# Loads of units 3 to 7 issued from ScalarE's queue, stores left on SyncE's

### What does this kernel compute?

```python
x_cat = concatenate([x, x[:, :, :-1, :]], axis=2)          # rows wrap around
out = conv_general_dilated(x_cat, weight, (1, 1), 'VALID', feature_group_count=384)  # weight (384, 1, 56, 1)
# result
x + (conv(group_norm(x)) + bias)
```

### What does the change do?

SyncE issues the loads of units 0 to 2 first, and then all stores in the order of the passes. The halves of units 3 to 7 are issued by ScalarE, each at a place (pass, channel) of its program, on ScalarE's own queue; the waits of units 6 and 7 for the stores that free their buffer move with them.

```diff
+SP_LOADS = 3
+ACT_LOADS = {(0, 2): (3, 0), (0, 5): (3, 1), (0, 8): (4, 0), (0, 10): (4, 1), (1, 3): (5, 0), (1, 5): (5, 1),
+             (2, 11): (6, 0), (3, 4): (6, 1), (4, 6): (7, 0), (4, 9): (7, 1)}
...
         def _(sp):
             def load(n):
                 for h in range(HALVES):
-                    if n >= XS:
-
-                        sp.wait_ge(out_stored[n % XS][h], stored(n - XS, h))
                     sp.dma_start(half_of(n, h), x[n, :, h * FREE:(h + 1) * FREE]).then_inc(x_loaded[n % XS][h], 16)
...
-            for n in range(1, XS - 1):
+            for n in range(1, SP_LOADS):
                 load(n)
-            store(0)
-            load(XS - 1)
-            store(1)
-            for i in range(2, len(PASSES)):
-                n = PASSES[i][0] - 1 + XS
-                if n < UNITS:
-                    load(n)
+            for i in range(len(PASSES)):
                 store(i)
...
+            def load(n, h):
+
+                if n >= XS:
+
+                    act.wait_ge(out_stored[n % XS][h], stored(n - XS, h))
+                act.dma_start(half_of(n, h), x[n, :, h * FREE:(h + 1) * FREE]).then_inc(x_loaded[n % XS][h], 16)
+
...
                     for j in steps_due("root", (i, c)):
                         root(j)
+                    if (i, c) in ACT_LOADS:
+                        load(*ACT_LOADS[i, c])
                     normalize(batches_due("act", (i, c)))
```

### What does the profiler show before the change?

How to read it: one execution, slowest core, us unless ns; L and a number is a source line. 1 busy time by engine, 2 the same in 40 slices (tenths; PEclk the granted TensorE clock), 3 DMA queues, 4 the chain that set the end, 5 groups by cost and what they waited for, 6 DMA issues and landing times.

```text
span 141.4 us, 1421 instructions; the slowest of 8 cores (136.6 to 141.4 us)
## 1 busy us (share of the span) xinstructions
PE 114.0 (81%) x338; PEld 85.3 (60%) x338; DVE 99.6 (70%) x240; ACT 75.0 (53%) x134; POOL 85.9 (61%) x157
## 2 busy tenths in 40 slices
PE   0895819999979988947989599349999998999950
PEld 0432318889848656715666377214678886999950
DVE  0258779999998999649957994099977647555510
ACT  4283051495683795591498476904377376432240
POOL 0001060799886899884599499803778799562150
PEclk9999999999999999999999999975799999999555
DMA  4899999999999999999789999999999999999705
GB/s 51 213 257 252 269 258 268 268 285 265 265 268 258 275 294 246 228 274 328 240 210 280 420 258 252 237 316 404 354 350 344 344 325 349 325 325 344 255 36 170
DMA packets 4755, 38.76 MB, mean 274 GB/s; under 512 B 716, under 2 KB 828, under 8 KB 1500
## 3 DMA queue, kind: packets, MB, share of 16 engines
q1 hardware_dynamic: 4748, 38.68, 93.3%
HBM read 19.41 MB, written 19.27 MB: 273 GB/s over the span
## 4 chain that ended last, share of the span: by engine, by line
DMA 45%; PE 27%; DVE 18%; SPq 3%; POOL 2%; issue 1%; POOLq 0%; ACT 0%
DMA xt<-x 38%; PE conv L630 27%; DVE st L450 12%; DMA out<-xt 8%; DVE xt L486 4%; SPq L334 2%; POOL xt L414 1%; DVE xn L463 1%; POOL xn L407 1%; POOLq L175 0%; SPq L345 0%; ACT kept L562 0%; SPq L347 0%; SPq L346 0%; DVE msum L469 0%
## 5 line engine op out<-in xcount | busy, mean ns | idle before, releaser
L630 PE MATMUL conv<-xn,taps 112*112 112x448 f32 (+2 forms) x264 | 96.8, 521 | 12.3 <-DVE xt L486 8.9
L630 PEld LDWEIGHTS conv<-xn,taps 112*112 112x112 f32 x264 | 73.2, 324 | 29.0 <-DVE xt L486 13.2
L450 DVE BATCH_NORM_STATS2 st<-xt 112x6 f32<-112x336 f32 x128 | 55.8, 493 | 16.9 <-DMA xt<-x 16.9
L414 POOL TENSOR_TENSOR xt<-xt,kept 112x448 f32<-112x448 f32 (+2 forms) x63 | 54.7, 884 | 20.0 <-ACT kept L562 19.8
L562 ACT ACTIVATE kept<-conv,bias_and_sides 112x448 f32<-112x448 f32 (+2 forms) x63 | 32.4, 527 | 33.1 <-PE conv L630 32.5
L486 DVE SCALAR_TENSOR_TENSOR xt<-conv,bias_and_sides,xt 112x448 f32<-112x448 f32 (+2 forms) x69 | 37.8, 549 | 13.1 <-PE conv L630 11.3
L546 ACT ACTIVATE xn<-xt,shift,rstd 112x672 f32<-112x672 f32 x39 | 35.2, 939 | 7.5 <-POOL shift L397 7.5
L407 POOL TENSOR_SCALAR xn<-xt,rstd,shift 112x672 f32<-112x672 f32 x18 | 16.7, 933 | 0.3
L595 PE MATMUL conv<-xn 56*112 56x384 f32 x14 | 9.9, 871 | 4.2 <-DMA xn<-shifted_taps 4.2
L380 POOL TENSOR_TENSOR dev<-st,nmean 112x32 f32<-112x32 f32 (+1 forms) x9 | 2.4, 268 | 14.2 <-ACT nmean L532 14.1
L537 ACT ACTIVATE std<-var,eps 112x8 f32<-112x8 f32 (+1 forms) x9 | 2.7, 296 | 11.9 <-DVE var L474 11.9
(11 more groups left out here) (23 smaller groups left out, 24.9 us busy)
## 6 DMA issues: line engine op xcount, KB each, us to landing
out<-xt SPq DMA_DIRECT2D x15, 1176.0 KB, 14.8
xt<-x SPq DMA_DIRECT2D x14, 1176.0 KB, 24.9
xt<-x SPq DMA_DIRECT2D x4, 588.0 KB, 9.0
out<-xt SPq DMA_DIRECT2D x2, 588.0 KB, 5.1
xn<-shifted_taps SPq DMA_DIRECT2D x1, 84.0 KB
xn<-row_picks SPq DMA_DIRECT2D x1, 36.8 KB
bias_and_sides<-columns SPq DMA_DIRECT2D x1, 21.9 KB, 2.7
```

What stands on the lines that cost most here:

```text
L414: nc.gpsimd.tensor_tensor(cell, cell, kept_of(i, c), ALU.add).then_inc(pool_added, 1)
L450: ins = nc.vector.bn_stats(st[:, j % RS, k - first, :], row[:, s * STATS_ROW:(s + 1) * STATS_ROW])
L630: nc.tensor.matmul(bank(i, c), taps[:, u // PER_GROUP, :, c], channel_of(xn, u % NS, i, c), start=True, stop=True).then_inc(conv_ready, 1)
```

### How fast was the old version?

| what | before |
|---|---|
| time, median of 3 runs | 146.57 us (143.46 to 146.97) |
| span of the profiled execution, slowest core | 141.4 us (cores 136.6 to 141.4); no time of its own was recorded |
| TensorE busy | 114.0 us (81%) |
| VectorE busy | 99.6 us (70%) |
| GpSimd busy | 85.9 us (61%) |
| ScalarE busy | 75.0 us (53%) |
| bytes read and written | 19.41 MB and 19.27 MB |

### What was expected?

Nearly full DMA engines and a chain through load 7 and TensorE were taken as the bounds. The sum 3 + 1 - 1, about 3 us off 146.57, was put down as 143.3 us, range 138.5 to 148.5.

### Faster or slower?

Change in run time: +1.7%.

The change made the kernel slower: 147.08 us median (145.5 to 150.9, 20 runs) against 145.73 us (142.94 to 148.23, 20 runs) for the kernel before, ratio 1.0167 with a 95% interval of 1.012 to 1.0214, so 1.2 to 2.1% more time. The forecast was 143.3 us. The ratio is larger than the quotient of the two medians (1.009) because it leaves out slow executions, in which one die ran longer at a lower clock or the time lay over 1.5% above the kernel's fastest.

A forecast was written before the change was run, and what follows sets the result against it.

The forecast's parts named there:

- The limits: Whole span: DMA packets fill 93.3% of 141.4 us, beside a chain through load 7 (91.9 us) and 42 us of TensorE.
- The reordering of stores: SyncE's program: blocked 40.6 us by loads waiting for stores; after the change each store leaves when its pass is done.
- The step that failed: Load 7, issued by ScalarE at 78 to 80 us: first half expected at about 88 to 89 us, minus 3 us.
- Mixing reads and writes: DMA engines: loads alone show 265 GB/s, stores alone 344, takeover slices 420 and 404; if mixing helps, minus 2 us more.
- Loads 4 and 5 late by 2 us: Loads sharing with stores may land 2 us later, and VectorE waits for them in its stats; 1 us in the sum.
- The way to slower that was named: VectorE's wait before 62.2 us grows 5 us or more behind loads 4 and 5: 150 us; over 2% slower 0.18.

### Why was the prediction wrong?

**Main cause.** Before the change SyncE stood still in front of load 7 and could not issue the store of unit 2, so the first half of load 7 had only the second half of the store of unit 1 beside it. On ScalarE's queue it shares the DMA engines with the store of unit 2 as well: 14.9 us from issue to landing instead of 8.8 (medians of the cores). With the store of unit 2 held until load 7 was in, and nothing else altered, it took 8.8 us again and the time fell from 147.08 to 142.77 us, while two other edits that left this sharing as it was (the loads of units 3 to 5 issued later; the second half of load 7 issued where ScalarE needn't stand still) took 146.79 and 146.53 us. With load 7 alone moved to ScalarE's queue the kernel took 151.49 us against 145.13; with the store of unit 2 held as well it took 147.75, though ScalarE stood still for a store nearly as long in both (7.4 and 6.8 us).

**The limits: right for the kernel before, but for one link.** The prediction said that full DMA engines and a chain through load 7 and some 42 us of TensorE set the end. The end followed load 7's first half by 49.4 us in the medians of both kernels. The chain was given with VectorE up to 71.6 us in front of the store of unit 1. On that core, core 6, unit 1 was complete at 59.4 us (the prediction itself said about 57), and on the other seven cores the profile's chain runs through the store of unit 0, for which SyncE waited (on core 1 up to 69.6 us). After the change the chain is no longer load 7's alone: ScalarE's stop lies beside it, and on one of the eight cores the chain doesn't contain load 7.

**The reordering of stores: right.** It said that SyncE would no longer be held up and stores would leave when ready. The store of unit 1 was issued at 62.8 us instead of 69.8, that of unit 2 at 74.0 instead of 86.4.

**The step that failed: load 7's first half at 88 to 89 us, 3 us gained.** Its issue came even earlier than estimated, 75.5 us instead of 78 to 80. But the way from there was taken as about 9 to 10 us, though the same sentence said that the load shares the engines with the store of unit 2. It took 14.9 us. The issue won 6.8 us, the sharing lost 6.1, and the first half landed at 91.3 us as before; the second came 1.6 us later (96.7). On the slowest core of the profiled execution they came at 95.2 and 100.5 us, and its chain, which ended last, runs through the second: 144.1 us instead of 141.4. The price could be estimated beforehand from the rate of the slices with loads alone, 265 GB/s: a half of 1176 KB takes about 4.5 us at it, so each half of a store whose bytes go out beside the load adds up to 4.5 us, and the store of unit 2 has two. The Trainium skill, page "DMA: Bandwidth & Descriptors", section "Queues, rings and completion order", says that every DMA engine goes round robin between the queues that have work, packet by packet. The nearly doubled time of the load beside that store (8.49 to 16.30 us on core 1 with only this load moved) agrees with it.

**Mixing reads and writes, priced at 2 us and entered in the sum as 1 without a reason: the rate rose, but it won nothing.** On core 1, 292 and 293 GB/s between 45 and 75 us stand against 271 and 259. It isn't a larger share of stores, which alone run faster: the stores' queue moved 1.84 MB in that stretch, where before two halves of a store, 2.4 MB, went out in it. The surplus was spent on stores that nothing waited for, and the DMA share of the last full window fell from 0.87 to 0.78. A better rate shortens the kernel only where the bytes of the limiting load come sooner. The Trainium skill, same page, section "Rules for kernel authors", says that spreading DMAs over issuing engines doesn't help bandwidth; here the rate rose with loads and stores on two queues, and the time rose all the same. (The sum of 3 us off 146.57 is 143.6; the forecast put down 143.3.)

**Loads 4 and 5 late by 2 us, 1 us lost: about right in size, but not the cost.** The second half of unit 5 landed 2.0 us later, that of unit 4 4.2 us, and VectorE of core 1 waited for neither. What was missed is unit 2, the last load on SyncE's queue, which shared with unit 3 and landed 2.8 us later, and at 41.1 us on the latest core, where VectorE was idle for 4.9 us before it. Issuing units 3 to 5 some 5 us later removed that (33.9 us) and left the time at 146.79 us.

**The way to slower that was named: not the one that came.** It was a wait of VectorE before 62.2 us that grows by 5 us or more, to 150 us in all. After the change VectorE of core 1 has no wait for a load between 42 and 95 us; the loss lies at load 7. ScalarE's stop behind the store of unit 1, 3.6 us, was not in the prediction and isn't the cost by itself: taken away, it left 146.53 us, and VectorE waited for load 7 instead, 7.9 us where it had been 1.4. What the stop costs by itself once load 7 is in time was not measured.

### What carries over to other kernels?

On full DMA engines the order of a single queue works as a priority. An issuing engine that stands still in front of a load also keeps the stores behind it off the engines, so before you remove such a wait, ask what will then be in flight beside the transfer that sets the end, and count its bytes into that transfer's time. If two queues are wanted, let the transfers that nobody waits for wait themselves until the urgent one has landed: here three lines turned 147.08 us into 142.77. The kernel before took 145.72 beside it, with ranges that overlap (4 and 7 runs). With load 7 alone moved the same three lines did not reach the kernel before (147.75 us against 145.13), so a hold is to be measured in its place.

### What did the hardware show unexpectedly?

- With loads and stores on two queues a core moved more in the same stretch: 291 to 293 GB/s on core 1 from 30 to 75 us after the change, against 259 to 272 before it. For the same bytes the packets took 89.5% of 144.1 us instead of 94.2% of 141.1. Whether it is the two directions side by side or the second queue as such was not taken apart.
- The first half of load 7, 1176 KB, took 14.9 to 16.4 us in the four kernels that had the store of unit 2 beside it on the other queue, against 8.1 to 9.2 us in the four kernels that kept the store of unit 2 away (medians of 8 cores).
- Undoing one late load moved the delay on to the next: unit 2 3.2 us earlier, unit 5 1.5 us later, and load 7's first half 1.3 us later, with no gain in time.
